# Relation loop of a three-layer graph network: the turned one-hot of the destination rows made by ScalarE in eight pieces a turn in place of one VectorE instruction

## The diff under test

`dhot` is no longer made by one VectorE instruction (`is_equal` over 128x2048 bf16) but by ScalarE, as Relu(1 - |row - destination|), in four pieces of 512 columns with two instructions each. The pieces are put behind the edge-type one-hots of the steps 0, 1, 2, 4 (Abs, into a new buffer) and 5, 8, 9, 10 (Relu). TensorE waits for the piece that it reads. The load of the next `dlow` waits for the four Abs pieces. Ahead of the loop ScalarE makes the eight pieces of turn 0 before it zeroes its part of the accumulator; that part is 31 of the 49 blocks where it was 37, and VectorE's is 18 where it was 12.

```diff
 CHAIN = U + 1
-EARLY = 12
+AWAY_AT, HOT_AT = (0, 1, 2, 4), (5, 8, 9, 10)
+EARLY = 18
...
         dlow, dhot = sb(ctx, "dlow", [P, U * P], BF16), sb(ctx, "dhot", [P, U * P], BF16)
+        daway = sb(ctx, "dst_distance", [P, U * P], BF16)
...
                 def low(i):
-                    after(sp, s_dhot, i)
+                    after(sp, s_daway, 4 * i)
...
                 indices(k, act, idx, s_idx, s_row, 0, 0)
                 indices(k, act, idx, s_idx, s_row, 0, 1)
+
+                def dst_away(i, q):
+                    act.wait_ge(s_dlow, 16 * (i + 1))
+                    after(act, s_dhot, 4 * i - 3 + q)
+                    settled(act, k.passed)
+                    o = slice(q * QS * P, (q + 1) * QS * P)
+                    nc.scalar.activation(daway[:, o], dlow[:, o], ACT.Abs, scale=-1.0, bias=k.iota_part[:, 0:1]).then_inc(s_daway, 1)
+
+                def dst_hot(i, q):
+                    act.wait_ge(s_daway, 4 * i + q + 1)
+                    after(act, s_vals, i)
+                    settled(act, k.passed)
+                    o = slice(q * QS * P, (q + 1) * QS * P)
+                    nc.scalar.activation(dhot[:, o], daway[:, o], ACT.Relu, scale=-1.0, bias=1.0).then_inc(s_dhot, 1)
+
+                for q in range(4):
+                    dst_away(0, q)
+                for q in range(4):
+                    dst_hot(0, q)
                 zeros = k.iota_row[:, 0:RW_COLS].unsqueeze(1).to_broadcast([P, NB - EARLY, RW_COLS])
                 nc.scalar.activation(acc[:, EARLY:NB, :], zeros, ACT.Copy, scale=0.0).then_inc(s_zero, 1)
...
+                        if not (isinstance(i, int) and i == TURNS - 1):
+                            if u in AWAY_AT:
+                                dst_away(i + 1, AWAY_AT.index(u))
+                            if u in HOT_AT:
+                                dst_hot(i + 1, HOT_AT.index(u))
                         if u == 6:
...
-                def dst_hot(i):
-                    dve.wait_ge(s_dlow, 16 * (i + 1))
-                    after(dve, s_vals, i)
-                    nc.vector.tensor_scalar(dhot[:, :], dlow[:, :], k.iota_part[:, 0:1], None, ALU.is_equal).then_inc(s_dhot, 1)
...
-                dst_hot(0)
...
-                            if u == 2:
-                                dst_hot(i + 1)
...
                 def dst_values(i, lo, hi, blocks):
                     if lo == 0:
-                        pe.wait_ge(s_dhot, i + 1)
                         after(pe, s_ed, i)
-                        settled(pe, k.passed)
+                    pe.wait_ge(s_dhot, 4 * i + hi // QS)
+                    settled(pe, k.passed)
```

More of the change, by code:

```diff
@@ L1701, in relation_steps @@
                                                        sem("x1_and_loop_stored"))
-        s_tab = sem("table")
+        s_tab, s_daway = sem("table"), sem("dst_distance")
         s_dlow, s_dhot, s_vals, s_ed, s_rest, s_dve = (sem("dst_low_in"), sem("dst_hot"), sem("dst_values"), sem("dst_score"),
```

## The computation

```python
def _L1_gnn_ref(h, rel_emb, weight_neighbor, a, W3, loop_weight, evolve_loop_weight, src, dst, etype):
    in_deg = jax.ops.segment_sum(jnp.ones((e,), h.dtype), dst, num_segments=n)
    loop_message = jnp.where((in_deg > 0)[:, None], h @ loop_weight, h @ evolve_loop_weight)
    W = (W3 @ a)[:, 0]
    w_src, w_dst, w_rel = (W[:d], W[d:2 * d], W[2 * d:])
    rel_e = rel_emb[etype]
    score = h[src] @ w_src + h[dst] @ w_dst + rel_e @ w_rel
    alpha = jnp.exp(jax.nn.leaky_relu(score))[:, None]
    alpha = alpha / jnp.sum(alpha, axis=1, keepdims=True)
    msg = (h[src] + rel_e) @ weight_neighbor * alpha
    agg = jax.ops.segment_sum(msg, dst, num_segments=n)
    return jax.nn.relu(agg) + loop_message
```

## Baseline

| | us |
|---|---|
| time before, median of 3 runs | 3714.77 (3713.61 to 3716.41) |
| the profiled execution, its own time | 3712.78 |
| the profiled execution, its span | 3710.9 |
| busy in the span: PE / DVE / ACT / POOL | 2753.2 / 2707.6 / 2733.9 / 2415.8 |
| first gather issued in the relation loop, and last one (starts, us from the span's start) | 2509.6 and 3569.4 |

### Its profile

The page is one execution under the profiler, slowest core; times in us unless marked ns, Lnnn a source line. Parts: engine busy times, 40 slices in busy tenths (PEclk is TensorE's granted clock), DMA queues, the critical chain, the costliest instruction groups (busy, mean ns, idle before and its releaser), DMA issues. The chain is left out here.

```text
span 3710.9 us, 79026 instructions
## 1 busy us (share of the span) xinstructions
PE 2753.2 (74%) x12202; PEld 1690.9 (46%) x12203; DVE 2707.6 (73%) x9198; ACT 2733.9 (74%) x7769; POOL 2415.8 (65%) x2523
## 2 busy tenths in 40 slices
PE   7476777777677548787777877667888888888888
PEld 5344444444444335454554554463333334443357
DVE  4577777777777946666676676677888888888875
ACT  3488787878878468988998898757666666666643
POOL 1577777777775057777777777407777777777730
PEclk9678777777777766767777777758999999999999
DMA  4544444444442245555555555345444454444442
GB/s 137 165 132 135 131 136 131 134 135 130 136 130 84 69 138 162 152 161 162 151 162 152 161 162 151 113 135 153 139 144 141 141 146 139 144 139 144 139 135 70
DMA packets 235363, 512.08 MB, mean 138 GB/s; under 512 B 65041, under 2 KB 127583, under 8 KB 235164
## 3 DMA queue, kind: packets, MB, share of 16 engines
q0 software_dynamic: 120240, 331.07, 31.9%
q1 hardware_dynamic: 111260, 175.43, 14.7%
q10 hardware_dynamic: 3664, 3.67, 0.4%
HBM read 476.02 MB, written 33.95 MB: 137 GB/s over the span
## 5 line engine op out<-in xcount | busy, mean ns | idle before, releaser
L944 POOL DMA_INDIRECT ring<-h_rows,idx x1664 | 1597.1, 960 | 722.7 <-issue 362.2
L1264 PE MATMUL sum<-ring,hot 128*128 128x264 f32 (+1 forms) x3328 | 1372.2, 539 | 43.2 <-ACT ring L1039 12.4
L1039 ACT ACTIVATE ring<-ring 128x64 f32<-128x64 f32 (+1 forms) x4160 | 1187.6, 364 | 1.2 <-issue 1.2
L1088 DVE TENSOR_TENSOR acc<-acc,sum 128x264 f32 (+1 forms) x1664 | 703.7, 423 | 476.3 <-PE sum L1264 451.4
L1758 POOL DMA_INDIRECT rows<-x_rows,idx x832 | 805.3, 968 | 361.0 <-issue 206.0
L1978 PE MATMUL sum<-rows,hot 128*128 128x458 f32 x1664 | 795.6, 590 | 170.0 <-DVE hot L1873 161.2
L1264 PEld LDWEIGHTS sum<-ring,hot 128*128 128x128 f32 x3328 | 734.8, 252 | 219.3 <-issue 65.5
L1066 DVE TENSOR_SCALAR hot<-iota_row,dst_step 128x128 f32<-128x128 f32 x1664 | 501.6, 302 | 101.0 <-PE sum L1264 82.5
L1882 DVE TENSOR_TENSOR acc<-acc,sum 128x458 f32 x832 | 522.8, 628 | 50.0 <-DVE acc L1882 21.6
L1978 PEld LDWEIGHTS sum<-rows,hot 128*128 128x128 f32 x1664 | 283.2, 194 | 418.6 <-DVE hot L1873 200.9
L1776 ACT ACTIVATE distance<-iota_row,et_step 128x200 f32<-128x200 f32 x832 | 374.7, 450 | 27.3 <-issue 15.1
(11 more groups left out here) (289 smaller groups left out, 3238.8 us busy)
## 6 DMA issues: line engine op xcount, KB each, us to landing
dlow<-dst_local_by_step SPq DMA_DIRECT2D x156, 512.0 KB
ring<-h_rows,idx POOLq DMA_INDIRECT x1664
elow<-relation_by_step SPq DMA_DIRECT2D x52, 512.0 KB
rows<-x_rows,idx POOLq DMA_INDIRECT x832, 2.8
x_rows<-xin SPq DMA_DIRECT2D x52, 128.5 KB, 2.4
x_block<-x_rows SPq DMA_DIRECT2D x52, 128.0 KB
x_and_loop_rows<-x_and_loop SPq DMA_DIRECT2D x52, 128.0 KB
h_rows<-hout SPq DMA_DIRECT2D x49, 130.0 KB, 2.0
```

Of the source, the lines that this page charges most:

```text
L944: pool.indirect_dma_start(out=ring[:, r * U + u, 0:D + C], out_offset=None, in_=rows_d, in_offset=bass.IndirectOffsetOnAxis(ap=idx[:, r * ...
L1039: last = nc.scalar.activation(ring[:, slot, o], ring[:, slot, o], ACT.Copy, scale=ring[:, slot, D + c:D + c + 1])
L1088: v.tensor_tensor(o, o, ps[u % 4][:, 0:W], ALU.add).then_inc(s_acc, 1)
L1264: nc.tensor.matmul(ps[u % 4][:, 0:W], hot[:, u, :], ring[:, r * U + u, :], start=True, stop=True).then_inc(s_mm, 1)
```

## A guess before measuring

The prediction took GpSimd's gathers to bound the relation loop, with ScalarE becoming the limit after the change; +7 us at the start and 0 to +3 in the turns gave 3723 us, range 3705 to 3744.

## On the chip

The kernel needs nearly the same time, 0.43% more.

| | before | after |
|---|---|---|
| time, median of 6 runs each, us | 3715.04 (3713.08 to 3719.15) | 3732.02 (3728.07 to 3733.16) |
| ratio of the times, 95% interval | | 1.0043 (1.0032 to 1.0054) |
| the profiled execution's own time / its span, us | 3712.78 / 3710.9 | 3732.34 / 3730.6 |
| relation loop: start of the first gather to start of the last, us | 1059.8 | 1074.1 |
| of it: to the 17th gather (step 0 of turn 1) | 22.4 | 31.6 |

The kernel became 17 us slower. The gathers' stretch is the part that the change touches; the rest of the program varied between 2651 and 2660 us from trace to trace in all eight kernels of this study, so its 5.4 us here are not put down to the change.

The account below looks back on a forecast made before the run.

Parts of the forecast that it names:

- GpSimd is the limit: Relation loop: GpSimd's 16 back-to-back gathers, 20.3 us a turn, set the pace; VectorE sometimes waits for gathered rows.
- 0.3 us collision: Relation loop: the gather beside VectorE's compare takes 1.25 us against 0.97; removing this wins about 15 us over 52 turns.
- The price of a piece: ScalarE in the loop: a piece of 512 columns takes about 0.65 us, eight take 5.2 us a turn.
- ScalarE becomes the limit: Relation loop: ScalarE's sum of 21.1 us, partly overlapped, gives 20.3 to 20.4 us a turn and eats the gain.
- 0 to +3 us for the turns: Relation loop: net change over all turns, with ScalarE's added work set against the gain from shorter gathers.
- The start costs 7 us: Ahead of the loop: ScalarE's zeroing ends near 2530 instead of 2523, GpSimd waits for the first product, everything shifts 7 us.
- The sum: Whole kernel: +7 us at the start and 0 to +3 in the turns give 3723 us.
- should nothing hide: Relation loop: none of ScalarE's added work overlaps; a turn of 20.7 us gives about 3742 us.
- The way to the other side: Loop: ScalarE's pauses hide almost wholly, -15 + 7 gives about 3706 us; chance of faster by over 0.2%: 0.25.

Follow-up runs that it names:

- Start alone: Against the kernel before: ScalarE makes the eight pieces of turn 0 and EARLY is 18, VectorE makes dhot inside the loop as before; 3724.63 us, ratio 1.0019.

## Afterwards

### Why the prediction held in its outcome, and where its terms were off

What happened: the relation loop was paced by GpSimd's gathers; the change took away the one VectorE instruction a turn that lengthened a gather (15 to 17 us won), but made the work behind ScalarE late, its index copies above all, 9 us at the start and 22 us in waits of the gathers over the turns; the sum, 14.3 us, is how much longer the gathers' stretch became (1059.8 to 1074.1 us), and most of the measured 17 us (3715.04 to 3732.02). The 22 us hang on one short pause of VectorE, ahead of a score that ScalarE waits for: with that pause moved behind the score and nothing else changed, no gather of the steady loop waited longer than 0.3 us and the kernel took 3710.62 us.

**GpSimd is the limit, and 0.75 us of VectorE time are worth only a 0.3 us collision.** Forecast: 15 us won over the loop. Shown: with the instruction cut to a sixteenth of its columns (0.25 us in place of 0.75) and nothing given to another engine, the kernel took 3699.65 us against 3717.3, and the gathers' stretch went from 1059.8 to 1044.9 us. The row that showed it beforehand was a gather of 1.25 us among gathers of 0.95, beside the bf16 compare. The Trainium skill, "SBUF — State Buffer", section "SBUF: two separate sides", says that a DMA issued by GpSimd has its descriptors made there, and that GpSimd can't write them while VectorE runs in a mode that takes both ports. By that rule the trace agrees. In 47 of the 52 turns of the kernel before, the compare began 0.25 to 0.44 us into a gather, and each of these gathers, 1.12 to 1.30 us long, ended 0.11 to 0.13 us after the compare (2811.54 and 2811.42 us in the turn at 2810 us). The same section calls this a block for the whole instruction, and that fits as well: the gather was held to the compare's end. It cost 0.17 to 0.35 us and not 0.75, as most of the gather's own 0.95 us passed beside the compare. The forecast's other premise, that VectorE waits for gathered rows, was right too (67.1 us in 1,000 us of the steady loop), though none of the rows that it named shows it.

**The price of a piece.** Forecast: about 0.65 us each, 5.2 us a turn. Measured: 706 and 613 ns, 5.3 us. Back to back they take 0.61 and 0.52 us, as the next instruction starts before the last ends, and some of ScalarE's pauses went: all that ScalarE does but wait for scores grew from 15.9 to 19.4 us a turn, 3.5 and not 5.2. So a piece cost what was forecast, but more of it was hidden than forecast: 19.4 us where 20.3 to 20.4 were expected.

**ScalarE becomes the limit, at 20.3 to 20.4 us a turn.** The size was near (20.48 measured, exponential to exponential; 20.39 before), the mechanism only half right. ScalarE's own 19.4 us would fit into the 20.1 us that GpSimd's turn takes without the collision. What fills the turn is a ring between ScalarE and VectorE: late exponential, late VectorE, VectorE's 1.17 us pause for reading 16 block numbers just ahead of the score that ScalarE waits for, late exponential. GpSimd hangs on it through the late index copy and late products. With that reading moved behind the score, and ScalarE's work the same, the kernel took 3710.62 us in place of 3732 (the kernel before took 3718.37 beside it); with the Relu pieces cut to a quarter and the pause left, 3712.83. Spreading the pieces evenly, which left the pause where it was, gave 3730.21. The forecast term of 0 to +3 us for the turns measured +5.1 us: 15 to 17 us won by shorter gathers, about 22 us lost in waits.

**The start costs 7 us, since GpSimd already waited there for the first product.** The size was short and the reason wrong. It waits for ScalarE's copy of the next turn's indices: the gather started 0.90 us behind it before and 0.91 us after, in all eight kernels 0.90 to 0.92 us behind it, and where only the loop part of the change was made the trace names the copy. The step that failed was to take the releaser's name from the row, where in the kernel after the first product had been done for 2.6 us (VectorE began to add it at 2541.95, and the gather started at 2544.56). The zeroing did end 6.2 us later, close to the forecast; the pieces of turn 1 that stand ahead of the copy in turn 0 added 3.0. Together 9.2 us. Start alone: 3724.63 us against 3717.3.

**The sum.** Forecast 3723 us, +8; measured 3732.02, +17. Of the 9 us between them about 2 are the pieces ahead of the first copy, 2 to 5 the turns, and some 3 lie outside the gathers' stretch, which varied by 9 us among the eight kernels though its code is the same. That the range held owes much to its width: 3705 to 3744 us reaches from 10 us under the kernel before to 29 over it. Its upper end was also worked out too low: "should nothing hide" was put at a turn of 20.7 us and 3742 us, but the forecast's own sum with nothing hidden is 21.1 us a turn, 0.8 over the 20.3, which makes 42 us over 52 turns and with the start about 3764.

**The way to the other side**, ScalarE's turn under 20.0 us, GpSimd still the limit, 3706 us, had the right numbers and lacked a condition: ScalarE's own 19.4 us did stay under 20.0. With the pause out of the ring the kernel came 8 us under the kernel before (3710.62 against 3718.37), as this way had it. Its terms were near, not exact: in the profiled run, the slowest of this kernel (3717.49 us), 11.9 us were won from the 17th gather on and 9.2 lost ahead of it, where the forecast had 15 and 7.

### What to carry to other kernels

When work moves to an engine with idle time, add its sum and then follow what that engine releases and waits for, round one whole turn: here an engine with 1.1 us of waiting left in each turn still held the others up, because of a short pause on its partner just ahead of what it waits for. Look at small instructions that stand behind the moved work in program order (here an 0.2 us index copy); they can be what the pacing engine lives on. And before counting an engine's microseconds as a gain, look for what that engine waits for; if it waits for another, only what it does to that other counts.

### What the runs showed of the hardware that was not expected

- A 128x2048 bf16 compare of 0.75 us on VectorE held the gather beside it until 0.11 to 0.13 us after the compare's end, in 47 of 52 turns. The gather became longer by 0.17 to 0.35 us, the more the later the compare began in it; cut to 0.25 us, the compare no longer lengthened it (0.94 to 0.95 us in the steady loop).
- Reading 16 numbers into VectorE's registers made a pause of 1.17 us before the next instruction, once a turn, in every kernel here where it stood ahead of the score; moved behind the score, it made one of about 1.25 us there.
- A gather that waited for its index copy started 0.83 to 0.92 us after the copy's end, while the rows often named another releaser.
- The granted TensorE clock, as a mean over the steady loop, was 0.97 of full speed before, 0.92 with the change and 0.96 with the block numbers moved; but 0.95 and 0.92 went with the same turn of 20.5 us, so it alone doesn't set the turn here.
